# An attention and gated-projection block: stores, transposes, row loads and sums in another order

### What is the reference?

```python
def attention(x, Wq, bq, Wk, bk, Wv, bv, Wo, bo):      # x: (4, 2048, 512)
    q, k, v = relu(x @ Wq + bq), relu(x @ Wk + bk), relu(x @ Wv + bv)
    e = einsum('bqd,bkd->bqk', q, k) / sqrt(512)
    e = exp(masked(e) - max(e))                        # causal
    y = einsum('bqk,bkd->bqd', e / sum(e), v)
    return relu(y @ Wo + bo)

def bottleneck(x2d, conv_w, conv_b, gamma, beta, lin_w, lin_b):
    xc = einsum('ngf,gf->ng', x2d.reshape(n, 128, 4), conv_w) + conv_b
    xa = gelu(batch_norm(xc) * gamma + beta)           # mean and variance over all rows
    return xa @ lin_w.T + lin_b

def ffn(x, weight, bias, so, si):
    v_out, i_out = top_k(softmax(bottleneck(x, *so)), 32)
    v_in, i_in = top_k(softmax(bottleneck(x, *si)), 32)
    out = scatter(take(x @ weight, i_out) * v_out)
    return out + scatter(take(x, i_in) * v_in) @ weight + bias

x = x + layernorm(attention(layernorm(x)))
return x + layernorm(ffn(layernorm(x)))
```

### What does the change do?

The store of the convolution slot comes five half steps behind its tile in place of six. In SyncE's queue the transposes of operand piece 1 come behind the row stores of h = 5, those of pieces 4 and 5 move from h = 6 to h = 7, behind the transposes of the attention tile. The loads of the rows of group g + 1 come in h = 0 of group g in place of h = 7 of group g - 1; their statistics on VectorE come together in h = 1, and the scale on GpSimd in h = 2. In openings, at h = 3 and 5, `sum_12` and `sum_22` come ahead of the convolution and the statistics.

```diff
 # SyncE
-                    for lag, move in ((-1, load_residual), (2, store_x1), (4, store_h2), (6, store_xc)):
+                    for lag, move in ((-1, load_residual), (2, store_x1), (4, store_h2), (5, store_xc)):
...
-                    if h == 5 and g + 1 < NG:
-                        transpose_h(g + 1, 1)
                     rows_of(H)
...
+                    if h == 0 and 0 < g and g + 1 < NG:
+                        for j in range(GROUP):
+                            load_x(g + 1, j)
                     if h == 4 and g + 1 < NG:
                         transpose_h(g + 1, 0, 2)
+                    if h == 5 and g + 1 < NG:
+                        transpose_h(g + 1, 1)
                     if h == 6 and g + 1 < NG:
-                        transpose_h(g + 1, 3, 4, 5)
+                        transpose_h(g + 1, 3)
                     if h == 7 and g < NG:
                         transpose_p(GROUP * g)
                     if h == 7 and g + 1 < NG:
-                        transpose_h(g + 1, 6)
-                    if h == 7 and g + 2 < NG:
-                        for j in range(GROUP):
-                            load_x(g + 2, j)
+                        transpose_h(g + 1, 4, 5, 6)
...
-                store_xc(TS - 5)
 # VectorE
                     elif h in (3, 5):
-                        late(H, (3, convolution), (1, attention_stats), (2, residual_stats))
-                        if kind:
+                        if kind and opening(g):
                             sum_12(kind, g)
                             sum_22(kind, g)
+                        late(H, (3, convolution), (1, attention_stats), (2, residual_stats))
+                        if kind and not opening(g):
+                            sum_12(kind, g)
+                            sum_22(kind, g)
+                        if kind:
                             lo_12(kind, g)
...
-                        if h == 0:
-                            ln_stats(g + 1, 0)
-                            ln_stats(g + 1, 1)
                         if h == 1:
-                            ln_stats(g + 1, 2)
-                            ln_stats(g + 1, 3)
+                            for j in range(GROUP):
+                                ln_stats(g + 1, j)
 # GpSimd
-                    if h == 1 and g + 1 < NG:
+                    if h == 2 and g + 1 < NG:
                         ln_scale(g + 1, 0, GROUP)
```

### Where does the old version spend its time?

How to read it: one execution, slowest core, us unless ns; L and a number is a source line. 1 busy time by engine, 2 the same in 40 slices (tenths; PEclk the granted TensorE clock), 3 DMA queues, 4 the chain that set the end, 5 groups by cost and what they waited for, 6 DMA issues and landing times. The chain is left out here.

```text
span 2269.8 us, 35462 instructions
## 1 busy us (share of the span) xinstructions
PE 2020.0 (89%) x11039; PEld 1110.8 (49%) x11039; DVE 1691.3 (75%) x3468; ACT 1147.4 (51%) x2496; POOL 1261.8 (56%) x1421
## 2 busy tenths in 40 slices
PE   7778998968899897789989678999899999999997
PEld 3545555544555554455555545554444444444443
DVE  7567575656757566586755668567899999999999
ACT  5344343333434333343433324433488888888885
POOL 5253352335335233543523444332499999999997
PEclk9999999989999998899999889999999999999999
DMA  5766466556656655765665666526322222222322
GB/s 199 194 147 160 132 150 142 137 144 152 157 131 150 145 135 149 154 162 129 146 150 124 168 143 159 145 67 147 107 77 96 93 89 93 94 98 84 103 76 69
DMA packets 387920, 295.05 MB, mean 130 GB/s; under 512 B 276370, under 2 KB 304658, under 8 KB 387732
## 3 DMA queue, kind: packets, MB, share of 16 engines
q1 hardware_dynamic: 362388, 212.03, 35.3%
q10 hardware_dynamic: 25344, 80.75, 13.8%
HBM read 165.27 MB, written 64.23 MB: 101 GB/s over the span
## 5 line engine op out<-in xcount | busy, mean ns | idle before, releaser
L726 PE MATMUL psum<-kT,qT 128*128 128x512 f16 (+3 forms) x1920 | 373.6, 353 | 20.6 <-DVE rows L1480 20.6
L726 PE MATMUL psum<-v,pT 128*128 128x512 f16 x1632 | 370.6, 385 | 10.6 <-DMA pT<-rows 10.4
L746 PE MATMUL psum<-hT_early,ring 128*128 128x256 f16 x2160 | 266.5, 285 | 66.1 <-DVE part L1417 38.2
L726 PEld LDWEIGHTS psum<-kT,qT 128*128 128x128 f16 x1920 | 184.1, 100 | 203.6 <-DVE rows L1480 22.6
L746 PEld LDWEIGHTS psum<-hT_early,ring 128*128 128x128 f16 x2160 | 217.7, 102 | 117.8 <-issue 49.6
L726 PEld LDWEIGHTS psum<-v,pT 128*128 128x128 f16 x1632 | 161.4, 99 | 200.0 <-issue 23.4
L1807 DVE MAX8 c<-cut 128x8 f32<-128x512 f32 x384 | 244.7, 679 | 0.0
L1417 DVE SCALAR_TENSOR_TENSOR part<-psum,part 128x512 f32<-128x512 f32 x180 | 124.1, 689 | 158.9 <-ACT part L1063 104.1
L746 PE MATMUL psum<-hT_late,ring 128*128 128x256 f16 x1620 | 194.0, 278 | 47.1 <-issue 26.2
L1921 POOL TENSOR_SCALAR ve<-mv 128x4 f32<-128x4 f32 (+1 forms) x19 | 4.1, 216 | 404.4 <-DVE mv L1400 404.3
L726 PE MATMUL psum<-w_o,vT 128*128 128x512 f16 x768 | 182.3, 396 | 42.2 <-DVE part L1417 34.7
(11 more groups left out here) (198 smaller groups left out, 3837.5 us busy)
## 6 DMA issues: line engine op xcount, KB each, us to landing
ring<-wc_scratch ACTq DMA_DIRECT2D x132, 512.0 KB, 4.1
xg<-x SPq DMA_DIRECT2D x64, 256.0 KB, 3.8
xr<-x SPq DMA_DIRECT2D x64, 256.0 KB, 3.4
h_scratch<-hb SPq DMA_DIRECT2D x64, 256.0 KB, 4.4
h<-h_scratch SPq DMA_DIRECT2D x64, 256.0 KB, 2.8
x<-x_scratch SPq DMA_DIRECT2D x64, 256.0 KB, 3.0
x_scratch<-xr SPq DMA_DIRECT2D x62, 256.0 KB, 4.0
out<-zn SPq DMA_DIRECT2D x59, 256.0 KB, 2.0
```

The lines of the kernel that those rows point to most:

```text
L726: mm = nc.tensor.matmul(outp, stat(a), mov(c), start=(n == 0 and k == 0), stop=(n == total - 1 and k == 2))
L746: mm = nc.tensor.matmul(P_BANKS[p][:, 256 * m:256 * (m + 1)], ring[:, p, a, c, P * m:P * (m + 1)], h[:, b, c, :], start=(first and m + c + ...
```

### What were the times without the change?

| | |
|---|---|
| median of 2 runs | 2278.45 us (2278.28 to 2278.61) |
| profiled execution: its own time, its span | 2271.61 us, 2269.8 us |
| TensorE busy | 2020.0 us, 89% |
| VectorE busy | 1691.3 us, 75% |
| ScalarE busy | 1147.4 us, 51% |
| GpSimd busy | 1261.8 us, 56% |
| granted TensorE clock, mean of the span | 0.961 of full speed |
| from 170 to 460 us: TensorE busy, clock | 271.56 of 290 us, 0.97 |
| from 460 to 550 us (an opening): TensorE busy, clock | 63.26 of 90 us, 0.87 |

### What did the forecast say?

TensorE was taken as the attention stage's busy engine, losing 72.9 us to VectorE's late sums; 55 us would go and about 10 come back, so 2278 less 45 gives 2233 us, between 2212 and 2260 us.

### What happened to the run time?

The kernel now needs 3.6% less time.

The kernel went from 2278.45 to 2196.41 us, a ratio of 0.964 (95% interval 0.9599 to 0.9681): 82 us faster, below the range that was given. The profiled execution took 2195.03 us with a span of 2193.2 us.

The account below looks back on a forecast made before the run.

Parts of the forecast that it names:

- the main cause: Attention stage: VectorE waits for the convolution slot's store 16 times, 106.4 us in all; nearly all expected to go.
- the order of the sums: Openings: sums put ahead of the convolution remove most of TensorE's second kind of wait, 8.49 us in the traced opening.
- the one issued at 477.40 us: Opening group at 460 us: the slot store that VectorE was said to stand 7.58 us for before refilling.
- The step that failed: Groups with longer attention: TensorE has other work in hand, so most VectorE time saved there buys nothing.
- the forecast's sum: Attention stage: of 72.9 us of TensorE waits for sums, 55 us go and about 10 us come back.
- the way feared in the forecast: Late operand transposes queue behind the attention tile's: 76 us lost against 45 won, about 2310 us; slower by over 2% 0.03.
- The 10 us that the forecast gave back: Attention stage: ScalarE's copies and sums that still wait for a product take back about 10 us.

### Why the prediction missed: the right wait, priced too low in groups with longer attention

The forecast was 2233 us, from a gain of 45; measured was 2196.41 us, a gain of 82. It named the main cause rightly, priced it wrongly, and gave the order of the sums a share that it does not have.

**The main cause: VectorE's wait for the convolution slot.** VectorE had only two slots for the convolution's values; the store that frees one left SyncE's queue behind transposes and row loads, and VectorE stood 106.4 us in 16 waits in front of the refill, ahead of everything else it owed TensorE. With the store moved ahead by a half step and nothing else changed, that wait is 1.2 us and the kernel takes 2208.41 us instead of 2280.36. With the store left late and a third slot added, the wait is gone and it takes 2202.8 instead of 2277.38. Both are 72 to 75 of the 82 us. The forecast that nearly all of the 106.4 us would go was right.

One row was misread on the way. In the opening at 460 us VectorE stood 7.58 us for a store, until 480.03 us, and the forecast took the one issued at 477.40 us for it. That is the other slot's. The one that released VectorE is issued at 475.67 us, 4.36 us ahead, near the store's median of 4.2 us from issue to landing. The queue of the kernel before:

```profile
475.19 0.43 SPq L580 DMA_DIRECT2D x_scratch<-xr  x1
475.67 0.43 SPq L593 DMA_DIRECT2D xc_scratch<-dsq  x1
```

The wait in such a queue is the issuing engine's: in the kernel before, SyncE stood 202.8 us in 39 waits for pieces that GpSimd had yet to make, with stores behind them.

```profile
SPq L539 <- POOL hhl L1929: 202.8, 39, 13.2
```

The Trainium skill ("DMA: Bandwidth & Descriptors", section "Anatomy of one DMA — SWDGE (gpsimd) path") says that a semaphore wait happens on the issuing sequencer before dispatch, and for SyncE's queue this trace agrees.

**The step that failed: "in groups with longer attention most of the VectorE time saved buys nothing".** The time was added up from TensorE's waits for projection sums, 72.9 us, of which about 65 lie in openings and at the output products that end them. But take a group from its first output product on TensorE to that of the next (a sequence has four, the first of them the opening): with the store alone moved the three later openings became 14.1 us shorter (241.2 to 227.1) and the eleven other groups 50.8 us (1132.0 to 1081.2). VectorE had stood 79.5 us for the slot in these eleven, so well over half of it was time. The third groups of the sequences bear the forecast out, with 4.7 us won for 28.2 us of waits; the second groups won 23.7 us for 35.6, and the fourth groups 22.4 us for 15.8. In a fourth group of a sequence, where attention is longest, VectorE stood 5.59 us for the slot, came late to the scores of the next tile and held their PSUM bank, and TensorE stood 6.37 us. The timelines of the kernel before, in the group from 722.76 to 844.70 us:

```profile
763.88 0.69 DVE L1542 TENSOR_REDUCE dsq<-prod 128x128 f32<-128x512 f32 x1 [5.59 <-DMA xc_scratch<-dsq]
...
781.97 0.69 DVE L1480 TENSOR_SCALAR_CACHE_REDUCE rows<-psum 128x512 f32<-128x512 f32 x1
...
782.73 4.02 PE L726 MATMUL psum<-kT,qT 128*128 128x384 f16 x12 [6.37 <-DVE rows L1480]
```

The windows of that group, before the change and with the store alone moved (length; busy time of TensorE, its weight loads, VectorE, ScalarE and GpSimd; granted clock; DMA):

```profile
722.76:844.70 121.94, 115.55 (x668) 65.25 (x667) 73.13 (x142) 42.66 (x80) 42.57 (x51) 0.97 0.58 137
```

```profile
693.79:808.00 114.21, 113.38 (x668) 64.52 (x667) 72.48 (x141) 42.56 (x79) 41.95 (x51) 1.00 0.60 143
```

It went from 121.94 to 114.21 us, and TensorE is then busy 113.38 of 114.21 us. Such waits for score rows were 20.6 us in 4 waits before, in the same list of waits as the sums, and the forecast left them out; they are 3.2 us with the store alone and gone after the change.

```profile
PE psum L726 <- DVE rows L1480: 20.6, 4, 6.6
```

In the terms of the forecast's sum: 65.7 of the 72.9 us of waits for sums went, not 55. The 20.6 us for score rows and 14.3 us of the matmuls' own time went too, which it had at nothing. About 25 us, not 10, came back as other waits of TensorE, among them 11.3 us ahead of the late operand pieces, 6.6 us for ScalarE's copies and 3.4 us for transposed probabilities.

**A second term left out: the clock.** The same matmuls took 1387.0 us before and 1372.7 after, 14.3 of the 76.6 us that the span lost. In that fourth group the granted clock was 0.97 on average with the 6.37 us of idle time, and 1.00, full speed at 2.4 GHz, once TensorE ran through. Right behind the idle time it was 0.50, the lower level, for 4.02 us, in which twelve score products ran; with the store alone moved the same twelve took 2.12 us. First the window of the kernel before, then the row with the store moved:

```profile
782.73:786.75 4.02, 4.02 (x13) 1.89 (x14) 1.16 (x4) 0.00 (x0) 3.86 (x5) 0.50 0.43 132
```

```profile
748.20 2.12 PE L725 MATMUL psum<-kT,qT 128*128 128x384 f16 x12 [0.81 <-DVE rows L1479]
```

That all of the 14.3 us is the clock's was not shown stall by stall; the clock of the whole span rose from 0.961 to 0.972.

**The sums ahead in openings were overvalued.** The forecast counted most of the 34.7 us that the output products wait. With the sums alone moved, a wait of that kind fell from 8.49 to 1.41 us, but the kernel took 2273.95 instead of 2280.36 us. The openings gained (the first 4.9 us, the next three 18.0 us), and the second groups, right behind them, lost 19.8 us (371.0 to 390.8). With the store moved as well it is the same: 21.3 us won in the later openings, 25.0 lost in the second groups. The traces show where the wait went: to ScalarE's copies of the next group's products. TensorE's waits for them in the four second groups went from 16.8 to 35.5 us with the sums alone. In the one behind the opening at 460 us ScalarE stood 5.32 us for GpSimd, ahead of the copies in its program, and TensorE 5.77 us for a copy:

```profile
547.84 0.81 ACT L1133 ACTIVATE ob<-ob,rs 128x512 f32<-128x512 f32 x1 [5.32 <-POOL rs L1963]
...
549.43 0.82 PE L746 MATMUL psum<-hT_early,ring 128*128 128x256 f16 x3 [5.77 <-ACT part L1063]
```

No run changed GpSimd's order to confirm it.

**The other moves in the queue win and lose about the same on top.** Alone they took the kernel from 2280.36 to 2217.76 us, since they too shorten the slot's wait (106.4 to 63.8 us); beside the store and the sums (2202.21 us) they make no difference to the time that the intervals tell apart. Behind that lie two parts: against the kernel with the store and the sums alone, the later openings are 9.2 us and the second groups 9.1 us shorter, but the third groups are 3.6 us and the three fourth groups 11.6 us longer (343.8 to 355.4). The loss in the fourth groups is the way feared in the forecast. After the change all six late transposes of the fourth group from 693.16 to 811.83 us are issued behind the transposes of the attention tile (four of the six came ahead of them before), TensorE stands 3.62 us ahead of the late products, and these take 5.76 us, where the same number takes 4.09 us at 768.30 us in the same group.

```profile
712.47 11.30 SPq L570 DMA_TRANSPOSE pT<-rows  x8
723.87 7.77 SPq L542 DMA_TRANSPOSE hT_late<-hhl  x6
...
730.26 5.76 PE L745 MATMUL psum<-hT_late,ring 128*128 128x256 f16 x36 [3.62 <-issue]
```

The forecast put 76 us on this way if most pieces came late. The idle time ahead of the late products that the profile puts down to nothing it shows ("issue") went from 26.2 to 37.5 us in all. The 10 us that the forecast gave back to ScalarE's copies and late sums was about right in kind: TensorE's waits for the copies went from 44.2 to 50.8 us.

### What carries over to other kernels?

When an in-order engine stands before a slot, everything behind it comes late: add up all waits of the bottleneck for that engine, in every part of the stage, and the slower clock behind them. When a store frees the slot, ask where in its queue it stands and what that queue waits for; an earlier store and one more slot (here without more memory) were worth the same. A wait that goes because work was put off should be priced together with the group behind it, where the next engine in line may hold the bottleneck instead.

### What did the runs show that was not expected?

Shortening the slot's wait, with some work moved off VectorE, won nearly as much as removing it. With only the transposes, the row loads and their statistics and scale moved, VectorE still stood 63.8 us in 16 waits, 4.0 us each where it was 6.7, and yet 63 of 82 us were won; TensorE's early products waited 3.1 us for sums where they had waited 38.2. That fits a picture in which TensorE has some work in hand and only the part of each wait beyond it costs time; it was not tried by lengthening the wait step by step. Part of it came from elsewhere: with only the statistics and their scale moved, which takes two statistics (2 x 0.9 us) off VectorE ahead of the sums, 19 us were won, about 1.3 us for each of the 15 groups, with the slot's wait no shorter (117.6 us).
